# First layer's segment sums in pairs: products that alternate between two 32-column strips, then four adjacency units

## The chip, the cores and the metric

The program runs on one core of a Trainium2 chip. The metric is the device time of the whole program in microseconds (us). A core has TensorE (PE in the profile; PEld are its weight loads), VectorE (DVE), ScalarE (ACT), GpSimd (POOL) and SyncE (SP). Each takes its instructions in program order; they meet through semaphores, and data moves between HBM and the on-chip memory by DMA queues that several of them feed. Products land in PSUM, from where ACT or DVE copies them.

## The reference, cut to what matters

A stack of four graph layers over 6250 nodes (128 features) and 106250 edges, sorted by their target node. The first layer sums the 128 attributes of all edges that end in a node, joins the sum with the node's own features and puts both through a two-layer perceptron; a residual and a layer norm follow.

```
def _L0_gnn_ref(nodes, edge_attr, senders, receivers, W1, b1, W2, b2):
    agg = jax.ops.segment_sum(edge_attr, receivers, num_segments=N_NODES)
    x = jnp.concatenate([agg, nodes], axis=1)
    h = jax.nn.relu(x @ W1 + b1)
    return h @ W2 + b2
```

The second and third layers also sum, over the same edges, but rows of the node table: `segment_sum(x[src], dst, ...)`. The kernel does that with a dense adjacency matrix, which it builds during the first layer's segment sums and keeps in HBM. The fourth layer (attention) needs the sums of 16 further edge attributes by target; they are taken in the same pass as the first layer's.

## The kernel before

**Windows.** The 6250 nodes are cut into 250 windows (`NLW`) of 25 nodes. The edges of a window are a run of at most 512 consecutive rows, on 128 partitions with 4 rows each (`CH = 4`). A window's sums are 4 products on TensorE (line 1526): a 128x32 one-hot matrix (which edge belongs to which of the window's slots, `onehot_l`) is the stationary operand, 128 features of the edges (`packed[i]`, float32) are streamed. 4 more products (line 1529) stream 17 columns: a one and the 16 attributes (`ea_one`). In the trace each float32 product is two instructions. The output of window `i` of a group of four stands in PSUM partitions `32*i` to `32*i+31`, so the window uses the `i`-th strip of 32 columns of the array. Four windows (`LB = 4`) fill the 128 partitions of one PSUM bank; two banks (`ps_w`) alternate. ACT copies a full bank (`copy_agg`, line 1138), TensorE turns the copy (`turn_agg`, lines 1542 and 1543), DVE adds it to the table (lines 2210 and 2212).

**Adjacency units.** Beside the windows, TensorE makes the adjacency matrix. A block of 250 nodes is 50 products of 128x128 by 128x245 (float16, line 1517), grouped in 14 units: 11 of four products, 3 of two (`UNITS = (4,) * 11 + (2,) * 3`). A unit is called u0 to u13 below. Units alternate between two PSUM areas (`ps_k[n % 2]`): unit n may start only when ACT has copied unit n-2 (`pe.wait_ge(key_copied, ...)`, line 1514). Their operands are one-hot matrices that DVE makes in sets (lines 2162 and 2165; 2 units a set, the last set 4), with two buffers, so a set may be made only when the units of the set two before it are summed.

**Order on TensorE.** A double block is 8 windows. There are 31; the first 5 have no units beside them, 25 (d = 5 to 29) have the 14 units of one adjacency block each, then one more and two single windows follow. In a double block with units each window is followed by two units, until the 14 are spent (windows 0 to 6; the last has none); after windows 3 and 7 comes `turn_agg`:

```
for s in range(2):
    for i in range(LB):
        window(2 * LB * d + LB * s + i, ..., s, t, 2 * (LB * s + i))
    if not (first and s == 0):
        turn_agg(2 * d + s - 1, 1 - s)
```

**Order on ACT.** In a block ACT copies u0 to u13 (line 1157) from PSUM into one of two buffers, each of a whole block (`part_a`, named `wide` and `slices` in the trace). After every second unit it issues one of seven stores of the block before, out of the other buffer (`store_part`, line 1144, 437.5 KB each). Before u0 it waits until all seven stores out of the buffer that it is about to fill have landed. The seventh of them is issued only behind the last unit of the block just ended:

```
act.wait_ge(adj_stored[s], 16 * SL * v)
...
    act.activation(to[...], ps_k[n % 2][...], ACT.Copy).then_inc(key_copied, 1)
    if n % 2 and not (first and s == 0):
        store_part(t - 1, 1 - s, n // 2)
```

**Loads.** SP loads the 512 rows of a window (256 KB, line 678) and its 16 attributes (32 KB, line 682) into a ring of four (`RING = 4`). The load of window w waits until window w-4 is summed (`group_summed`, line 676). POOL then copies the 16 attributes beside the ones (`features`, line 975), which line 1529 waits for (`ea_ready`). During the first five double blocks POOL also issues indirect DMAs (line 959), one between each two windows.

**One-hots of the windows.** DVE makes the stationary operand of two windows at a time (`make_pair`, line 2202), in two buffers; pair q waits until pair q-2 is summed.

Of the kernel before, what the change touches and what calls it, by code (L numbers as in the profile page):

```python
# [13 lines left out]
P = 128  # L14
CH = 4
# [8 lines left out]
NSUM = 1 + EF  # L24
# [18 lines left out]
def gnn_stack(nc, t, out):  # L43
# [32 lines left out]
    NU = len(UNITS)  # L76
    LW = 25
    LO = 32
    NLW = N // LW
    LB = 4  # L80
    LBLOCKS = -(-NLW // LB)
    LPAIRS = NLW // 2
    DOUBLES = NLW // (2 * LB)
# [31 lines left out]
    with ctx:  # L115
# [9 lines left out]
        def dram(name, shape, dt=F32):  # L125
# [29 lines left out]
        packed = [rows[:, i, :, :].rearrange("p c f -> p (c f)")[:, 0:CH * P].rearrange("p (c f) -> p c f", f=P)  # L155
                  for i in range(RING)]
# [9 lines left out]
        ea_one = sb("ea_one", [P, RING, CH, NSUM])  # L166
# [7 lines left out]
        onehot_l = [sums_b[:, n * 2 * CH * LO:(n + 1) * 2 * CH * LO  # L174
                                                                                  ].rearrange("p (c n w) -> p c n w", n=2, w=LO) for n in range(2)]
# [133 lines left out]
        start = sb("start", [P, 16])  # L309
# [12 lines left out]
        ps_w = [ps[4 + n][:, 0:P + NSUM] for n in range(2)]  # L322
# [44 lines left out]
        ea_ready = sem("ea_ready")  # L367
# [27 lines left out]
        group_summed = sem("group_summed")  # L395
# [91 lines left out]
        def arrived0(i, v):  # L487

            return rows_loaded[i], 32 * (v + 1)
# [954 lines left out]
        def _(pe):  # L1444
# [11 lines left out]
            for n in range(2):  # L1456
                pe.wait_ge(prep_dve, n + 1)
                for c in range(CW):
                    for j in range(HJ):
                        mm = pe.transpose(ps[2 * n + c][:, HR * j:HR * (j + 1)],  # L1460
                                          lists_f[n][:, j, :].rearrange("r (p c) -> r c p", c=CW)[:, c, :], ident[0:HR, 0:HR])
# [4 lines left out]
            for k in range(2):  # L1466
                mm = pe.matmul(ps[3][0:1, WP * k:WP * (k + 1)], starts[:, 2, k:k + 1], ident[0:WP, 0:WP], start=True, stop=True)
# [41 lines left out]
            def unit(t, n):  # L1509

                at = sum(UNITS[0:n])
                j = max(j for j in range(len(SETS)) if SET_AT[j] <= at)
                pe.wait_ge(key_ready, len(SETS) * t + j + 1)
                pe.wait_ge(key_copied, NU * t + n + 1)
                for x in range(UNITS[n]):
                    g, i = divmod(at + x - SET_AT[j], 2)
                    mm = pe.matmul(ps_k[n % 2][:, x, :], row_1h[j % 2][:, g, :, i], key_1h[j % 2][:, g, :, i], start=True, stop=True)  # L1517
                mm.then_inc(key_summed, 1)

            def window(w, v, i, pair, s, t=None, n=0):  # L1520

                pe.wait_ge(onehot_ready, pair + 1)
                pe.wait_ge(*arrived0(i, v))
                to = ps_w[s][LO * i:LO * (i + 1), :]
                for c in range(CH):
                    pe.matmul(to[:, 0:P], onehot_l[i // 2][:, c, i % 2, :], packed[i][:, c, :], start=(c == 0), stop=(c == CH - 1))  # L1526
                pe.wait_ge(ea_ready, w + 1)
                for c in range(CH):
                    mm = pe.matmul(to[:, P:P + NSUM], onehot_l[i // 2][:, c, i % 2, :], ea_one[:, i, c, :],
                                   start=(c == 0), stop=(c == CH - 1))  # L1530
                mm.then_inc(group_summed, 1)
                if t is not None and n < NU:
                    unit(t, n)
                if t is not None and n + 1 < NU:
                    unit(t, n + 1)

            def turn_agg(b, s, n=P):

# [6 lines left out]
            def double_block(d, t=None, first=False, beside=None):  # L1545

                for s in range(2):
                    for i in range(LB):
                        window(2 * LB * d + LB * s + i, 2 * d + s, i, 4 * d + 2 * s + i // 2, s, t, 2 * (LB * s + i))
                    if not (first and s == 0):  # L1550
                        turn_agg(2 * d + s - 1, 1 - s)
                    if beside and s == 0:
                        beside()

            def segment_sums():

                double_block(0, first=True, beside=turn_edge_weights)
                double_block(1)
                turn_uncovered(2)
                double_block(2, beside=lambda: count_uncovered(2))  # L1560
                double_block(3)
                turn_uncovered(4)
                double_block(4, beside=lambda: count_uncovered(4))
                turn_slots()
                with pe.Fori(0, NP) as t:
                    double_block(t + BUILD_AT, t)
                with pe.Fori(BUILD_AT + NP, DOUBLES) as d:
                    double_block(d)
                for n in range(2):
                    window(NLW - 2 + n, 2 * DOUBLES, n, LPAIRS - 1, 0)  # L1570
                turn_agg(LBLOCKS - 2, 1)
                turn_agg(LBLOCKS - 1, 0, 2 * LO)
                pe.wait_ge(agg_added, LBLOCKS)
                pe.wait_ge(key_copied, 2 + NU * NP)
# [197 lines left out]
            for n, a in enumerate((begB[:, :], endB[:, :], *(meanB[:, h, :] for h in range(HEADS)))):  # L1772
                mm = pe.transpose(ps_m[0:TN, 64 + n * NT:64 + (n + 1) * NT], a, ident[0:NT, 0:NT])
# [1221 lines left out]
```

## Time and profile before

| | |
|---|---|
| time, median of 3 runs | 3248.39 us (3245.28 to 3255.02) |
| span of the profiled execution, first to last instruction | 3225.4 us |
| busy share of the span: PE / DVE / ACT / POOL | 75% / 48% / 26% / 45% |
| adjacency copies of ACT (line 1157) | 350, first at 156.04 us |
| first layer's segment products (lines 1526 and 1529) | from 56.5 to 640 us |

The profiled execution has no time of its own beside its span; the runs' median lies 23.0 us above the span, and that difference is taken as the launch and the end around it. The profile's times are counted from the span's start. A timeline row gives start, duration, engine, line, operation, output and inputs, shape of the first operand and how many instructions were merged; in square brackets how long the engine stood idle before it and what ended that. In the rows of stretches, each engine's busy time (and number of instructions) is followed by the granted TensorE clock (1.00 is 2.4 GHz, 0.50 is 1.2 GHz), the busy share of the DMA engines and GB/s.

### The profile page before, as it was taken

The numbers are of one execution on the slowest core, as the hardware profiler recorded it, in microseconds if no ns is written. First come the engines' busy times: TensorE is split into PE (matmuls) and PEld (weight loads), VectorE is DVE, ScalarE is ACT, GpSimd is POOL, SyncE is SP. The second block draws the span as 40 slices with busy tenths as digits, with TensorE's granted clock in tenths as the row PEclk, the third lists the DMA queues.
The fourth block names the chain that finished last, engine by engine and source line by source line (L and its number), as shares of the span: only waits on it lengthen the run. The fifth ranks groups of instructions, "written<-read, shape, count | busy, mean of one in ns | idle before, by whom it ended". The sixth has DMA issues, their size and how long they took to land.

```text
span 3225.4 us, 60495 instructions
## 1 busy us (share of the span) xinstructions
PE 2421.9 (75%) x17774; PEld 1951.3 (60%) x17775; DVE 1535.4 (48%) x3512; ACT 826.1 (26%) x1247; POOL 1435.4 (45%) x1502
## 2 busy tenths in 40 slices
PE   3799999899999944999969993999301077777765
PEld 2677777687788724888858881333101066666644
DVE  5677776433211274333343335888871033333367
ACT  0088888555000241000010001444111000000033
POOL 4522222123000031212224447777887777777775
PEclk9899999998999966999989995999755555555578
DMA  5589999823888527888779994444344344444411
GB/s 161 142 267 297 293 294 296 283 66 93 267 282 281 189 58 238 270 268 267 231 241 293 290 274 131 138 136 139 108 126 133 105 107 107 107 106 107 100 38 43
DMA packets 437649, 594.53 MB, mean 184 GB/s; under 512 B 156263, under 2 KB 286516, under 8 KB 437046
## 3 DMA queue, kind: packets, MB, share of 16 engines
q1 hardware_dynamic: 254379, 386.03, 39.5%
q10 hardware_dynamic: 132995, 132.97, 13.1%
q0 software_dynamic: 50208, 74.70, 9.5%
q8 instruction: 34, 0.56, 0.1%
q14 instruction: 33, 0.27, 0.0%
HBM read 460.05 MB, written 133.83 MB: 184 GB/s over the span
## 4 chain that ended last, share of the span: by engine, by line
PE 42%; POOL 26%; issue 11%; DMA 11%; ACT 4%; DVE 3%; SPq 1%; ACTq 1%; DVEq 0%; POOLq 0%
POOL rows L940 24%; PE ps L1646 23%; PE ps L1526 3%; DMA slices<-adjacency 3%; PE ps L1517 3%; PE ps L1587 2%; ACT wide L1157 2%; ACT slices L1157 2%; DMA x_rows<-yb 2%; PE ps L1801 1%; PE ps L1712 1%; PE ps L1713 1%; PE ps L1683 1%; DMA rows<-x_rows,src_i 1%; DMA adjacency<-wide 1%
## 5 line engine op out<-in xcount | busy, mean ns | idle before, releaser
L940 POOL DMA_INDIRECT rows<-x_rows,src_i x832 | 862.6, 1037 | 255.9 <-issue 248.2
L1646 PE MATMUL ps<-slices,wide 128*128 128x250 f16 x7350 | 827.7, 271 | 40.5 <-DMA slices<-adjacency 40.4
L1646 PEld LDWEIGHTS ps<-slices,wide 128*128 128x128 f16 x7350 | 715.8, 98 | 128.1 <-issue 22.6
L1587 PE MATMUL ps<-sums_b,rows 128*128 128x57 f32 x800 | 195.1, 423 | 263.9 <-DMA rows<-x_rows,src_i 188.8
L1587 PEld LDWEIGHTS ps<-sums_b,rows 128*128 128x128 f32 x800 | 178.2, 328 | 280.7 <-issue 165.9
L975 POOL TENSOR_TENSOR ea_one<-ea,ones 128x64 f32<-128x64 f32 x250 | 128.4, 514 | 406.2 <-DMA ea<-in_edge_attr 369.9
L1526 PE MATMUL ps<-rows,sums_b 128*32 128x128 f32 x2000 | 277.8, 285 | 13.6 <-DMA ea<-in_edge_attr 7.3
L2316 DVE TENSOR_TENSOR wide<-wide,ps 128x57 f32 x416 | 89.3, 215 | 381.4 <-PE ps L1587 352.5
L1587 PE MATMUL ps<-sums_b,slices 128*128 128x57 f32 x864 | 205.5, 418 | 70.7 <-DVE sums_b L2304 70.6
L1526 PEld LDWEIGHTS ps<-rows,sums_b 128*32 128x32 f32 x2000 | 205.4, 113 | 63.4 <-issue 49.4
L1587 PEld LDWEIGHTS ps<-sums_b,slices 128*128 128x128 f32 x864 | 196.5, 333 | 71.3 <-DVE sums_b L2304 71.0
L1412 ACT ACTIVATE hT<-ident,wloop 125x125 f32<-125x125 f32 x150 | 46.2, 387 | 700.4 <-DMA wloop<-loop_weight,end_i 700.4
L1157 ACT ACTIVATE wide<-ps 128x980 f16<-128x980 f32 (+1 forms) x182 | 195.3, 1173 | 52.4 <-PE ps L1517 31.0
L1157 ACT ACTIVATE slices<-ps 128x980 f16<-128x980 f32 (+1 forms) x168 | 180.2, 1174 | 37.1 <-DMA adjacency<-slices 19.0
L998 POOL MEMSET wide<- 128x6250 f32 x3 | 15.9, 5312 | 353.1 <-PE ps L1755 350.2
L1881 PE MATMUL ps<-slices 128*102 128x512 f16 x624 | 159.7, 393 | 7.6 <-DVE slices L2758 7.6
L1312 ACT ACTIVATE wide<-ps 128x1024 f16<-128x1024 f32 x104 | 106.5, 1024 | 210.4 <-PE ps L1903 207.1
L2449 DVE SCALAR_TENSOR_TENSOR wide<-ps,scale,wide 128x250 f32 (+1 forms) x75 | 35.8, 477 | 254.1 <-PE ps L1646 247.8
L2758 DVE TENSOR_SCALAR slices<-wide,slot_p 128x2048 f16<-128x2048 f16 x156 | 108.7, 753 | 55.0 <-ACT wide L1312 54.9
L2771 DVE SCALAR_TENSOR_TENSOR aT<-hT,seg_i,ps 102x1024 f16<-102x1024 uint8 x104 | 127.9, 1265 | 6.4 <-PE ps L1881 6.4
L1881 PEld LDWEIGHTS ps<-slices 128*102 128x102 f16 x624 | 71.2, 127 | 92.1 <-issue 55.8
L1517 PE MATMUL ps<-aT,sums_b 128*128 128x245 f16 x650 | 102.5, 276 | 29.9 <-ACT wide L1157 15.2
(379 smaller groups left out, 3530.3 us busy)
## 6 DMA issues: line engine op xcount, KB each, us to landing
slices<-adjacency SPq DMA_DIRECT2D x525, 437.5 KB, 5.3
rows<-in_edge_attr SPq DMA_DIRECT2D x250, 256.0 KB
adjacency<-wide ACTq DMA_DIRECT2D x91, 437.5 KB, 4.1
adjacency<-slices ACTq DMA_DIRECT2D x84, 437.5 KB, 3.8
x_of_edges<-rows SPq DMA_DIRECT2D x108, 256.0 KB, 2.2
slices<-x_of_edges ACTq DMA_DIRECT2D x108, 256.0 KB
rows<-x_rows,src_i POOLq DMA_INDIRECT x832
xb<-x_rows SPq DMA_DIRECT2D x100, 125.0 KB
```

The costliest lines, as they stand in the source:

```text
L940: pool.indirect_dma_start(out=packed[i][:, c, :], out_offset=None, in_=table, in_offset=bass.IndirectOffsetOnAxis(ap=rows_of, axis=0)).the ...
L975: pool.tensor_tensor(ea_one[:, i, :, 1:NSUM], ea[:, i, :, :], ones[:, 0:CH * EF].rearrange("p (c f) -> p c f", f=EF), ALU.mult).then_inc(e ...
L1157: act.activation(to[:, x:x + size, :, :], ps_k[n % 2][:, 0:size, :].rearrange("p x (q r) -> p x q r", r=WN), ACT.Copy).then_inc(key_copied, 1)
L1312: act.activation(low[:, s, SH * b:SH * (b + 1)], ps_s, ACT.Copy).then_inc(low_copied, 1)
L1517: mm = pe.matmul(ps_k[n % 2][:, x, :], row_1h[j % 2][:, g, :, i], key_1h[j % 2][:, g, :, i], start=True, stop=True)
L1526: pe.matmul(to[:, 0:P], onehot_l[i // 2][:, c, i % 2, :], packed[i][:, c, :], start=(c == 0), stop=(c == CH - 1))
L1587: mm = pe.matmul(ps_a[i][:, width * h:width * (h + 1)], of[:, n, :], weighted[:, i, n, :, :].rearrange("p h w -> p (h w)"), start=(c == 0) ...
L1646: mm = pe.matmul(ps_d[b], high_low[:, part, QS * s + q, :], slices[:, s, PN * q:PN * (q + 1)], start=(s == 0 and q == 0 and part == 0), st ...
L1881: mm = pe.matmul(ps_g[:, b, SQ * c:SQ * (c + 1)], tab_b[:, h, :, :, :].rearrange("p n h i -> p (n h i)"), lowT[:, s, h, SH * b + SQ * c:SH ...
L2316: v.tensor_tensor(acc, acc, part, ALU.add).then_inc(psum_free, 1)
L2758: op = v.tensor_scalar(lowT[:, s, k, :], low[:, s, :], slot_p[:, k:k + 1], None, ALU.is_equal)
L2771: v.scalar_tensor_tensor(picked[:, b, :], hi_b[:, s, SH * b:SH * (b + 1)], seg_i[0:QR, 0:1], ps_g[:, b, :], ALU.is_equal, ALU.mult).then_i ...
```

## The change

TensorE now takes the windows of one pair together. It waits for the loads of both, then issues the 4 products of line 1526 of both windows in turn (first of window i, first of window i+1, second of i, ...), so that consecutive products belong to different 32-column strips; then it waits until POOL has made both windows' attributes and does the same with the four products of 17 columns. Both windows are reported as summed at the last products. After the pair come up to four units instead of two after each window: u0 to u3, u4 to u7, u8 to u11, then u12 and u13. The number of products, their operands, the PSUM places, the other engines' programs and all buffers stay.

```diff
-            def window(w, v, i, pair, s, t=None, n=0):
+            def window_pair(w, v, i, pair, s, t=None, n=0):
 
+                two = (i, i + 1)
+                to = {x: ps_w[s][LO * x:LO * (x + 1), :] for x in two}
                 pe.wait_ge(onehot_ready, pair + 1)
-                pe.wait_ge(*arrived0(i, v))
-                to = ps_w[s][LO * i:LO * (i + 1), :]
+                for x in two:
+                    pe.wait_ge(*arrived0(x, v))
                 for c in range(CH):
-                    pe.matmul(to[:, 0:P], onehot_l[i // 2][:, c, i % 2, :], packed[i][:, c, :], start=(c == 0), stop=(c == CH - 1))
-                pe.wait_ge(ea_ready, w + 1)
+                    for x in two:
+                        pe.matmul(to[x][:, 0:P], onehot_l[i // 2][:, c, x % 2, :], packed[x][:, c, :],
+                                  start=(c == 0), stop=(c == CH - 1))
+                pe.wait_ge(ea_ready, w + 2)
                 for c in range(CH):
-                    mm = pe.matmul(to[:, P:P + NSUM], onehot_l[i // 2][:, c, i % 2, :], ea_one[:, i, c, :],
-                                   start=(c == 0), stop=(c == CH - 1))
-                mm.then_inc(group_summed, 1)
-                if t is not None and n < NU:
-                    unit(t, n)
-                if t is not None and n + 1 < NU:
-                    unit(t, n + 1)
+                    for x in two:
+                        mm = pe.matmul(to[x][:, P:P + NSUM], onehot_l[i // 2][:, c, x % 2, :], ea_one[:, x, c, :],
+                                       start=(c == 0), stop=(c == CH - 1))
+                        if c == CH - 1:
+                            mm.then_inc(group_summed, 1)
+                if t is not None:
+                    for m in range(n, min(n + 4, NU)):
+                        unit(t, m)
...
                 for s in range(2):
-                    for i in range(LB):
-                        window(2 * LB * d + LB * s + i, 2 * d + s, i, 4 * d + 2 * s + i // 2, s, t, 2 * (LB * s + i))
+                    for i in range(0, LB, 2):
+                        window_pair(2 * LB * d + LB * s + i, 2 * d + s, i, 4 * d + 2 * s + i // 2, s, t, 2 * (LB * s + i))
...
-                for n in range(2):
-                    window(NLW - 2 + n, 2 * DOUBLES, n, LPAIRS - 1, 0)
+                window_pair(NLW - 2, 2 * DOUBLES, 0, LPAIRS - 1, 0)
```

## Rows read from the trace of the kernel before

**Rows 1.** The page's first line.

```profile
span 3225.4 us, 60495 instructions
```

**Rows 2.** Stretches: the block loop, and 10 us of the front; columns as said above.

```profile
200.00:600.00 400.00, 373.45 (x3915) 299.13 (x3914) 284.91 (x431) 329.69 (x346) 91.89 (x172) 1.00 0.94 295
120.00:130.00 10.00, 9.33 (x92) 8.24 (x93) 3.56 (x9) 0.58 (x2) 3.71 (x8) 0.73 0.57 153
```

**Rows 3.** Chain of waits, 318 to 342 us, one block: start, duration, what.

```profile
318.62 3.72 DMA adjacency<-slices
...
325.56 0.99 PE ps L1526 x8
...
330.71 0.99 PE ps L1526 x8
...
335.40 0.99 PE ps L1526 x8
...
337.35 3.52 DMA adjacency<-wide
```

**Rows 4.** Timeline of ACT, the block before that: u0, u1-u2, u3, u4, u9-u10.

```profile
303.72 1.29 ACT L1157 ACTIVATE wide<-ps 128x980 f16<-128x980 f32 x1 [1.96 <-DMA adjacency<-wide]
...
304.87 2.41 ACT L1157 ACTIVATE wide<-ps 128x980 f16<-128x980 f32 x2
...
307.11 1.32 ACT L1157 ACTIVATE wide<-ps 128x980 f16<-128x980 f32 x1
308.64 1.29 ACT L1157 ACTIVATE wide<-ps 128x980 f16<-128x980 f32 x1 [0.21 <-PE ps L1517]
...
314.94 2.42 ACT L1157 ACTIVATE wide<-ps 128x980 f16<-128x980 f32 x2
```

**Rows 5.** Timeline of PE in that block: window 1, u2, u3, window 2.

```profile
303.96 1.06 PE L1526 MATMUL ps<-rows,sums_b 128*32 128x128 f32 x8
304.86 0.40 PE L1529 MATMUL ps<-ea_one,sums_b 128*32 128x17 f32 x8
305.20 0.62 PE L1517 MATMUL ps<-aT,sums_b 128*128 128x245 f16 x4
306.20 0.62 PE L1517 MATMUL ps<-aT,sums_b 128*128 128x245 f16 x4 [0.39 <-ACT wide L1157]
306.75 1.06 PE L1526 MATMUL ps<-rows,sums_b 128*32 128x128 f32 x8
```

**Rows 6.** Timeline of PE, 98 to 101 us: one window's end, the next without a unit between.

```profile
99.11 0.31 PE L1529 MATMUL ps<-ea_one,sums_b 128*32 128x17 f32 x5
99.24 0.30 PE L1526 MATMUL ps<-rows,sums_b 128*32 128x128 f32 x1
99.27 0.25 PE L1529 MATMUL ps<-ea_one,sums_b 128*32 128x17 f32 x3
99.37 0.93 PE L1526 MATMUL ps<-rows,sums_b 128*32 128x128 f32 x7
```

**Rows 7.** Chain of waits, 50 to 165 us: by line, then the loads of two windows.

```profile
by line: DMA ea<-in_edge_attr 16.9%; issue 16.7%; POOL slices L959 12.6%; PE ps L1526 10.7%; POOL ea_one L975 4.6%; PE ps L1529 4.3%; ACT wide L1157 4.2%; PE ps L1505 3.9%; SPq L678 2.2%; PE ps L1517 2.1%; SPq L676 1.9%; DVE slices L2185 1.
...
125.97 0.27 SPq L676
...
128.43 4.26 DMA ea<-in_edge_attr
```

**Rows 8.** Timeline of DVE in the block of rows 4: one set of unit operands.

```profile
307.08 0.69 DVE L2162 TENSOR_TENSOR sums_b<-iota_k,early_w 128x1024 f16<-128x1024 f16 x1 [1.12 <-PE ps L1517]
307.69 1.17 DVE L2165 TENSOR_TENSOR aT<-iota_k,early_w 128x1960 f16<-128x1960 f16 x1
```

**Rows 9.** Timeline of PE, 117 to 124 us: products after two gaps.

```profile
118.10 0.33 PE L1529 MATMUL ps<-ea_one,sums_b 128*32 128x17 f32 x5 [1.40 <-POOL ea_one L975]
...
120.67 0.61 PE L1529 MATMUL ps<-ea_one,sums_b 128*32 128x17 f32 x8 [0.77 <-POOL ea_one L975]
...
121.83 1.92 PE L1526 MATMUL ps<-rows,sums_b 128*32 128x128 f32 x8
```

## The prediction, made before the changed kernel was run

> **What bounds the kernel now.** I began with the page's first line, because the terms below are added to its span of 3225.4 us [rows 1]; the median of the runs, 3248.4, lies 23.0 above it. Then the stretch of 200 to 600 us, the block loop [rows 2]: TensorE is busy for 373 of 400 us at a granted clock of 1.00, which invites the reading that TensorE is the bound; but ACT (330 us) and the DMA engines (0.94) are nearly as full, so a share doesn't decide. The chain of waits does [rows 3]. One adjacency block goes from store to store, 337.35 - 318.62 = 18.73 us, and the chain in it is a loop: the seventh store of the old buffer must land (3.72 us) before ACT may copy u0 into it, ACT works through the units, and behind the last one it issues the next seventh store. The reader should count the products of line 1526 on that chain: three groups of eight in a block of eight windows. They are windows 2, 4 and 6, the first behind u3, u7 and u11. The other five run while ACT copies or waits for the store, and are on no path.
>
> Why windows 2, 4 and 6, the timelines of ACT and PE show. ACT copies at 2.41/2 = 1.2 us a unit, start to start (307.11 - 304.87)/2 = 1.12; only u3 to u4 takes 308.64 - 307.11 = 1.53 [rows 4]. On PE u3 starts at 306.20, as soon as u1 is copied; 0.55 later window 2 starts (306.75) [rows 5], which takes 305.20 - 303.96 = 1.24 as window 1 does, and 0.65 after it u4 can be copied: 0.55 + 1.24 + 0.65 = 2.44, and 306.20 + 2.44 = 308.64. ACT's two copies (u2, u3) cover 2.03 of that. So ACT is late by 0.41, and each 0.1 that stands longer between u3 and u4 is 0.1 more for the block. u7/u8 and u11/u12 are the same with windows 4 and 6.
>
> **The change part by part.** (1) The order. Behind u3, u7 and u11 stood one window; now a pair stands there. Windows 1, 3, 5 and 7, which move in beside them, were off the path, so taking them from their old places saves nothing while ACT's loop is the bound. With d = (time of a pair) - 1.24, the path of a block grows by 3d, and 25 blocks by 75d.
>
> (2) The alternation decides d. The trace has no two streams of 128 columns in two strips at once. The nearest rows: at the end of a window the first product of the next strip starts at 99.24, ahead of three small products of the old strip that stand before it in the program, and those keep their 0.03 us rhythm [rows 6]. So strips do run beside each other. Bounds: fully side by side a pair lasts as long as one window, d = 0; nothing makes it shorter, since each strip has a whole window's products to pass. One after the other, d = 1.24, which is 75 x 1.24 = +93 us. I take the value near rows 6, d = 0.1 (0.05 in each of the two groups for the second strip's later start): +7.5 us.
>
> The Trainium skill, page "TensorE: Matmul & The Clock Gate", section "Part 3: Packing small matmuls — row/col tiling", says that products start and end strictly in program order. In rows 6 one starts ahead of three older ones, so there the measurement decides. By the rule, since each float32 product is two instructions in one strip, the second strip could be used only from the second instruction on, nine steps of 0.11 instead of eight, d = 0.2, +15 instead of +7.5.
>
> (3) Two loads instead of one. A pair starts only when both windows' loads are there, and both ring places come free together. In rows 7 a window is reported at 125.97, the second window's last DMA is issued at 128.43 and lands 4.26 later: 6.7 us from release to both loads, 7.1 with POOL's copy. When places come free is read from rows 3, one period of 18.73 earlier: windows 4 and 6 end at 330.71 + 1.24 - 18.73 = 313.2 and 335.40 + 1.24 - 18.73 = 317.9. The pair behind u3 has the places of 317.9 and is wanted at 325.6, 7.7 later: enough. The first pair of a block is tighter: places of 313.2, loads there by 319.9 to 320.3; then pair and u0 (1.34 + 0.65) end at about 322.1, against ACT's start at 318.62 + 3.72 + 0.1 = 322.4. It fits by 0.3 to 0.4, which a landing somewhat later uses up. From below 0; from above 1 us a block (25 us), if loads wait for stores as the 3.5 to 3.7 us landings of rows 3 do. I take 0.2 a block: +5.
>
> (4) DVE. A set of operands is 0.69 + 1.17 = 1.86 us [rows 8]. Set 1 of the next block can be made from u13 on, which the store at 318.62 follows, and is wanted when u0 is copied, at 322.4 + 1.3 = 323.7; set 3 is made from u3 on and is wanted by u6, three copies later. Covered; without cover each set would cost its 1.86. The waits of PE hold nothing but PE's own queue, units and `turn_agg`; ACT, which waits for the units, is counted above. SP and POOL see the same order.
>
> (5) The clock. Now PE is idle only in short pieces. After the change four windows' worth of products lie side by side, about 4 x 1.14 = 4.6 us a block less PE time, and the idle time collects at the turn of a block: PE has nothing to do between u1 (about 322.5, by the times of (3)) and the copy of u0 (323.7), nor for most of the 1.1 us after u2. That is like the place in the front where a gap of 1.40 and one of 0.77 stand shortly before eight products that take 1.92 us instead of 1.06 [rows 9]; the stretch around it had a granted clock of 0.73, between 1.2 and 2.4 GHz [rows 2]. If it falls so in a block, the pair behind u3 takes about 1.0 more and u4 0.4 more: 1.4 us. From below 0, from above 25 x 1.4 = 35 us. I take one block in three: 8 x 1.4 = +11.
>
> The same page, section "HAM oscillation — how this bites in real kernels", has this mechanism: pauses between bursts put the engine back to half rate, and each burst pays again. Rows 9 agree (1.92 against 1.06).
>
> (6) Outside the loop, where the windows run without units, lines 1526 and 1529 are 10.7 + 4.3% of the chain from 50 to 165 us [rows 7], 17 us, of which alternation may take half, -8. But the same chain is mostly loads and POOL (16.9% and 12.6 + 4.6%), which a pair waits for twice; I take half of the gain, -4, bounds -8 to +8.
>
> Sum: 7.5 + 5 + 11 - 4 = +19.5 on 3225.4, that is 3245 for the span and, with the 23.0 around it, 3268 us.
>
> **The rivals.** *Nothing changes* (not slower): strips fully side by side, the clock holds, loads are in time. Then the chain has the same three windows' length per block, DMA landing included, and the small gain of the front remains: 3248 - 2 = 3246. For it: the clock is 1.00 through the loop; against it: the margins of 0.3 us and the idle piece at the turn. It decides from d below 0.05. *TensorE was the bound after all* (faster): if ACT's lateness of 0.41 behind u3, and the like behind u7, came from the sum of PE's work and not from the one window, a shorter sum would bring u4 and u8 on time, from the point where u3 to u4 on PE falls below the 2.03 that ACT's copies cover: 25 x 2 x 0.4 = -20, 3228. For it PE's 373 of 400 us; against it that u3 had waited 0.39 for ACT [rows 5], so PE had time to spare there. *The strips don't overlap*: +93 of (2), less the front's gain, 3340. Against it rows 6; for it, that those show small products only. *The clock falls in every block*: 35 instead of 11, 3292.
>
> **How the numbers follow.** Forecast (3255 to 3283) 0.47; nothing changes (3239 to 3257) 0.27; faster 0.10; clock in every block (3284 to 3305) 0.09; no overlap 0.07. A measurement of this kernel can tell about 0.3% (9.7 us) from no change. Faster: 0.10 and a little of "nothing changes", 0.13. Same: most of that rival and the forecast's lower edge, 0.29. Slower: the rest, 0.58. The range leaves out no overlap, most of faster and the clock's upper end: 3238 to 3296.
>
> **What would show it.** In the changed trace the chain of waits should still go store, u0, ..., store, with three pairs in each block. Step 1 is right if u3 to u4 on ACT takes 1.53 + d, and wrong if it falls to 1.12. Step 2: from the first product of a pair to the unit behind it 1.24 + d. Step 3: waits of PE for loads at a block's first pair. Step 5: a granted clock under 1.00 between 200 and 600 us, and products at twice their length behind the turn of a block. If the loop's stretch gets shorter by more than 10 us, the reading that only three windows count is wrong.

## The result and the profile after

The changed kernel takes 3312.3 us (median of 4 runs, 3298.9 to 3319.0) against 3246.8 for the kernel before; over all runs the ratio is estimated at 1.0194, 95% interval 1.0175 to 1.0214. It is slower, as forecast, but by 65 us and not by 20; 3312 lies outside the range of 3238 to 3296. Of the runs below, one execution of e14 and one of e15 fell into a slow state with a low clock and are left out of the ratios.

The page's first line of the changed kernel answers [rows 1], the stretch of the block loop answers [rows 2] (columns as there):

```profile
span 3297.3 us, 60320 instructions
```

```profile
200.00:600.00 400.00, 272.83 (x3431) 198.78 (x3428) 252.08 (x378) 284.90 (x301) 83.07 (x150) 0.88 0.81 259
```

In [rows 2] TensorE was busy for 373 us of these 400, at a clock of 1.00. Now it is 273 at 0.88, and ACT has 301 instructions instead of 346: TensorE's work has shrunk, and the loop runs slower. What TensorE and ACT wait for says why. These are the waits of the same stretch (engine, output, line, what it waits for: us in total, times, longest), first before, then after:

```profile
...
ACT wide L1157 <- DMA adjacency<-wide: 21.4, 9, 2.8
ACT slices L1157 <- DMA adjacency<-slices: 19.0, 8, 2.9
```

```profile
...
PE ps L1529 <- DMA ea<-in_edge_attr: 43.7, 17, 3.5
ACT wide L1157 <- DMA adjacency<-wide: 14.0, 4, 4.2
ACT slices L1157 <- DMA adjacency<-slices: 10.0, 3, 3.6
...
PE ps L1529 <- DVE sums_b L2206: 4.7, 3, 2.3
```

Before, PE has no wait for a load in the list, and what stops the loop once a block is ACT's wait for the store. After, PE waits for loads 17 times for 43.7 us. That is the front pair of nearly each block: in 23 of the 24 turns from block to block, PE waited 1.3 to 3.5 us there, in 20 of them for a load and in three (2.2 to 2.3 us) for DVE's one-hots of the windows (line 2206).

The timeline of ACT (columns as in [rows 4]) over two blocks of the changed kernel:

```profile
302.60 1.28 ACT L1157 ACTIVATE slices<-ps 128x980 f16<-128x980 f32 x1 [5.46 <-PE ps L1517]
...
309.01 1.28 ACT L1157 ACTIVATE slices<-ps 128x980 f16<-128x980 f32 x1 [1.61 <-PE ps L1517]
...
319.19 0.72 ACT L1157 ACTIVATE slices<-ps 128x490 f16<-128x490 f32 x1
...
324.85 1.28 ACT L1157 ACTIVATE wide<-ps 128x980 f16<-128x980 f32 x1 [4.80 <-PE ps L1517]
...
329.76 1.29 ACT L1157 ACTIVATE wide<-ps 128x980 f16<-128x980 f32 x1 [0.22 <-PE ps L1517]
```

The rows are u0, u4 and u13 of one block, then u0 and u4 of the next. A block goes from u0 to u0; it has a part from u0 to u13 and a turn from u13 to the next u0, here 324.85 - 319.19 = 5.66. u0 to u4 takes 6.41 in the first block and 4.91 in the second; in [rows 4] it was 308.64 - 303.72 = 4.92. The timeline of PE (as in [rows 5]) has the reason:

```profile
299.31 1.92 PE L1529 MATMUL ps<-rows,sums_b 128*32 128x128 f32 x16 [3.20 <-DMA ea<-in_edge_attr]
...
306.00 1.92 PE L1529 MATMUL ps<-rows,sums_b 128*32 128x128 f32 x16
...
312.25 1.07 PE L1529 MATMUL ps<-rows,sums_b 128*32 128x128 f32 x16
313.15 0.41 PE L1534 MATMUL ps<-ea_one,sums_b 128*32 128x17 f32 x16
313.49 1.07 PE L1517 MATMUL ps<-hT 128*128 128x245 f16 x8
...
318.75 0.27 PE L1548 MATMUL ps<-ident,xT 128*17 128x128 f32 x1
321.82 1.65 PE L1529 MATMUL ps<-rows,sums_b 128*32 128x128 f32 x16 [2.80 <-DMA ea<-in_edge_attr]
```

A pair at full clock lasts 313.49 - 312.25 = 1.24 us, exactly one window of [rows 5]: the second window costs nothing. Behind a wait of 3.20 us the same 16 products take 1.92 us, the 1.2 GHz level, and so does the pair behind u3 (306.00).

Where the 72 us between the two spans went (the means are over all 25 blocks of the ACT timeline, or 24 turns):

| | before | after | us in all | forecast |
|---|---|---|---|---|
| u0 to u13 | 15.12 | 15.88 | x25: +19 | +7.5 (strips), +11 (clock) |
| turn | 3.46 | 5.16 | x24: +41 | +5 (loads) |
| up to the first u0 | 156.0 | 159.9 | +4 | -4 |
| behind the last u13 | 2608.4 | 2616.5 | +8 | 0 |

The 41 us of the turns are not the loads' alone. In 17 of the 24 turns u0's copy waits for TensorE, and it starts 2.91 us after the front pair in the mean; behind a pair at full clock it is 1.90. The 17 x 1.0 = 17 us between them are the clock's. The other 24 us, 1.0 a turn, are what late loads and the store cost; in the remaining 7 turns u0's copy waits for the store.

The 8 us at the end are probably not the change's: the three kernels below that keep the old order of windows and units (e7, e8, e12) have 2611 to 2617 there.

### The profile page after: what moved, and what is told of

It reads as the page before. It is cut to its first block, busy times and chain, and to the rows that moved or that the text cites. A ratio compares the mean times of both kernels' runs of the same rounds, so it can differ in the third digit from the quotient of the medians.

```text
span 3297.3 us, 60320 instructions
## 1 busy us (share of the span) xinstructions
PE 2332.3 (71%) x17774; PEld 1850.7 (56%) x17775; DVE 1538.3 (47%) x3512; ACT 823.0 (25%) x1247; POOL 1430.7 (43%) x1502
## 4 chain that ended last, share of the span: by engine, by line
PE 40%; POOL 26%; DMA 12%; issue 11%; ACT 3%; SPq 3%; DVE 3%; ACTq 1%; DVEq 0%; POOLq 0%
POOL rows L940 24%; PE ps L1650 22%; DMA slices<-adjacency 3%; PE ps L1529 3%; DMA ea<-in_edge_attr 3%; PE ps L1517 2%; PE ps L1591 2%; DMA x_rows<-yb 2%; ACT wide L1157 1%; PE ps L1716 1%; PE ps L1805 1%; PE ps L1717 1%; PE ps L1687 1%; DMA rows<-x_rows,src_i 1%; ACT slices L1157 1%
## 5 line engine op out<-in xcount | busy, mean ns | idle before, releaser
L1529 PE MATMUL ps<-rows,sums_b 128*32 128x128 f32 x2000 | 172.3, 327 | 98.1 <-DMA ea<-in_edge_attr 82.3
L1529 PEld LDWEIGHTS ps<-rows,sums_b 128*32 128x32 f32 x2000 | 127.0, 130 | 132.0 <-issue 109.6
L1517 PE MATMUL ps<-aT,sums_b 128*128 128x245 f16 x650 | 110.3, 291 | 103.7 <-ACT wide L1157 54.7
L1517 PEld LDWEIGHTS ps<-aT,sums_b 128*128 128x128 f16 x650 | 51.5, 102 | 156.6 <-ACT wide L1157 78.4
## 6 DMA issues: line engine op xcount, KB each, us to landing
slices<-adjacency SPq DMA_DIRECT2D x525, 437.5 KB, 5.4
adjacency<-wide ACTq DMA_DIRECT2D x91, 437.5 KB, 4.2
adjacency<-slices ACTq DMA_DIRECT2D x84, 437.5 KB, 4.1
```

What stands on the lines that cost most here:

```text
L1529: pe.matmul(to[x][:, 0:P], onehot_l[i // 2][:, c, x % 2, :], packed[x][:, c, :], start=(c == 0), stop=(c == CH - 1))
```

## The experiments

All are compared with the kernel before, in runs on the same chip. P is the period of a block; the times are in us. "PE's waits" are those ahead of the windows' products in the 25 blocks, nearly all for loads (52 of the 59 us in the changed kernel, the rest for DVE's one-hots). P, its parts, the waits and the clock are of the one profiled execution. Most of these lie within some 10 us of the median time; that of before lies 20 us below it (see the 23.0 us near the end), that of after 13, so small differences in these columns aren't the medians' differences.

| | time | ratio, 95% interval | P | u0 to u13 | turn | PE's waits in the loop | clock, 200 to 600 |
|---|---|---|---|---|---|---|---|
| before | 3247 | | 18.58 | 15.12 | 3.46 | 0 | 1.00 |
| after | 3312.3 | 1.0175 to 1.0214 | 21.01 | 15.88 | 5.16 | 59 | 0.88 |
| e1_serial | 3318.1 | 1.0196 to 1.0237 | 21.57 | 17.53 | 4.05 | 13 | 0.92 |
| e2_offsets_ahead | 3286.5 | 1.0099 to 1.0149 | 20.43 | 16.19 | 4.23 | 10 | 0.91 |
| e3_filler | 3276.6 | 1.0065 to 1.0111 | 19.91 | 15.29 | 4.61 | 22 | 1.00 |
| e5_ahead_filler | 3263.2 | 1.0031 to 1.0061 | 19.66 | 15.18 | 4.48 | 0 | 1.00 |
| e10_half_loads | 3237.1 | 0.9963 to 0.9986 | 18.73 | 15.15 | 3.58 | 0 | 1.00 |
| e15_ahead_filler_early | 3245.3 | 0.9980 to 1.0006 | 18.86 | 15.14 | 3.72 | 3 | 1.00 |
| e9_after_ahead_early | 3244.5 | 0.9987 to 1.0014 | 19.18 | 15.34 | 3.83 | 43 | 0.95 |
| e14_units_first | 3290.8 | 1.0098 to 1.0152 | 20.54 | 15.67 | 4.85 | 49 | 0.91 |
| e13_units_first_all | 3272.8 | 1.0054 to 1.0094 | 20.18 | 15.21 | 4.97 | 54 | 0.92 |
| e7_before_ahead | 3256.8 | 1.0024 to 1.0051 | 19.40 | 15.22 | 4.18 | 0 | 0.99 |
| e8_before_early | 3225.4 | 0.9915 to 0.9963 | 18.13 | 15.12 | 3.01 | 0 | 1.00 |
| e12_before_early_turn | 3218.9 | 0.9893 to 0.9934 | 18.01 | 14.94 | 3.07 | 0 | 1.00 |

The theory after these profiles: (a) the loads of a pair come free together and land too late for the front pair of the next block; (b) PE's longer idle piece lets the clock fall; (c) two windows' loads issued together stretch the seventh store. The rival: the products themselves, or the order, cost the time.

**The products in turn or one window after the other.**

```diff
-                for c in range(CH):
-                    for x in two:
+                for x in two:
+                    for c in range(CH):
```

(in both product groups). Expected:

> The changed kernel with one edit: the products of a pair stand one window after the other instead of in turn; waits, reports and units stay. Theory A (the alternation does its work: a pair lasts 1.24 us like one window; the loss is at the turn of a block, from loads that come too late, and from clock falls): without it a pair lasts 2.48, each of the three pairs on the path of a block adds 1.24, u0 to u13 goes from 15.1 to 18.8 us, the clock stays at 1.00 as TensorE is fuller, and the time rises by some 30 to 90 us over the changed kernel, to 3340 to 3400. Rival (the strips don't matter, the four units in a row are the cost): 3312, u0 to u13 as in the changed kernel.

Missed: the time hardly moved. PE's timeline of this kernel shows one pair:

```profile
299.76 1.20 PE L1529 MATMUL ps<-rows,sums_b 128*32 128x128 f32 x13
300.70 0.27 PE L1534 MATMUL ps<-ea_one,sums_b 128*32 128x17 f32 x3
300.80 0.27 PE L1529 MATMUL ps<-rows,sums_b 128*32 128x128 f32 x1
...
301.46 1.06 PE L1517 MATMUL ps<-hT 128*128 128x245 f16 x8
```

It lasts 301.46 - 299.76 = 1.70 us, not 2 x 1.24: small products of the first window start (300.70) ahead of products of line 1529 that stand before them (300.80), in the other strip. So d is 0.46 without alternation and 0 with it, and u0 to u13 grows by the forecast's 3d: its shortest blocks take 16.5 instead of 15.1, and 3 x 0.46 = 1.4. The rule of the Trainium skill, page "TensorE: Matmul & The Clock Gate", section "Part 3: Packing small matmuls — row/col tiling", that products start strictly in program order, does not hold here: these rows decide. Of the 41 us that the longer blocks lose, the turns give back 27 (4.05 against 5.16, waits of 13 us against 59), as the loads have longer to land. That points to late loads, and not to the products, as the loss.

**Row offsets read before the wait.** In the changed kernel SP waits for a free place, then reads the window's row offset into a register, then issues the load.

```diff
+            def read_ahead(w):
+                for n in range(2):
+                    sp.reg_load(wins[n], win_at[0:1, bass.ds(w + n, 1)])
...
-                sp.reg_load(win, win_at[0:1, bass.ds(w, 1)])
-                at = sp.snap(win, min_val=0, max_val=E - GE)
+                at = sp.snap(wins[i % 2], min_val=0, max_val=E - GE)
...
                     load_window(RING * v + i, i)
+                    if i % 2:
+                        read_ahead(RING * v + i + 1)
```

> The changed kernel with one edit: SP reads the row offsets of the next two windows into registers before it waits for the pair, not between the report and the loads. Theory A (loads late at the turn of a block): the second window's last DMA is issued about 1.7 us after the report instead of up to 4.1, the stretch from u13 to the next u0 falls from 5.2 us in the mean towards 4.0, 24 x 1.2 = 29 us less, about 3283; the clock still falls in about half of the blocks (u0 to u13 of 16.5 there). Rival B (the clock alone is the loss, the loads only seem late because TensorE is slow): no change, 3312. Rival C (the landing under DMA load is the delay, not the issue): under 10 us less.

It took 26 us off, as Theory A had it. First why the loads were late, from the chain of waits of the changed kernel (start, duration, what):

```profile
313.31 0.29 PE ps L1534 x16
...
313.67 0.75 SPq L676
...
315.65 1.43 SPq L676
...
317.77 3.92 DMA ea<-in_edge_attr
...
321.82 1.61 PE ps L1529 x16
```

Released at 313.6, landed at 321.7: 8.1 us, where [rows 7] gave 6.7. The difference is in the two register reads, 0.75 + 1.43 = 2.18, where that chain had two of 0.27 (at 125.97, in [rows 7], and at 127.47); the last landing itself, 3.92, is shorter than the 4.26 there. Over the 24 turns of the changed kernel the front pair starts 8.3 us after the release in the median, in e2 5.9. Line 676 alone (min/median/max ns, 200 to 600 us), before and after:

```profile
L676 SPq TENSOR_LOAD <-ub x172: 264/987/1372, 199.2 to 597.7; - x172
```

```profile
L676 SPq TENSOR_LOAD <-ub x151: 265/544/1444, 200.6 to 599.9; - x151
```

So the slow reads are no product of the change: they were there before, and cost nothing, as one window at a time had time enough. What slows them isn't shown. The Trainium skill, page "Runtime: NRT & Kernel Launch", section "The ~15µs preamble/postamble breakdown", puts the register loads from HBM at a kernel's launch at about 1.3 us. No run here shows those; the reads of this loop, out of on-chip memory, take anything from 0.26 to 1.44. With the reads ahead the chain of e2 at the same place is a store, not a load:

```profile
311.68 5.08 DMA adjacency<-wide
```

and TensorE's waits fell from 59 to 10 us. But 23 of 25 blocks still have u0 to u13 over 15.6 (14 before this edit): the clock kept falling, now with waits for loads of 0.7 us at most. TensorE has done the front pair, u0 and u1 in time and then stands idle, as ACT waits for the store; the products of u2 and u3 behind that take 2.12 us, twice the 1.07 of u0 and u1:

```profile
318.21 2.12 PE L1525 MATMUL ps<-aT,sums_b 128*128 128x245 f16 x8 [3.10 <-ACT wide L1165]
```

That idle piece is 3.0 us in the median of the turns.

**Products that keep PE busy.** Products of the identity matrix whose result nobody reads: 8 ahead of a block's first pair, 4 ahead of u2, 2 ahead of u3.

```diff
+            def fill(k):
+                for _ in range(k):
+                    pe.matmul(ps[4][:, 2 * P:3 * P], ident[:, :], ident[:, :], start=True, stop=True)
```

> The changed kernel with products added whose results nobody reads (128x128 float32 of the identity: 8 before the first pair of a block, 4 before u2, 2 before u3), which keep TensorE at work where it would stand idle. Theory A (two causes, loads and clock): the clock stays at 1.00 through the block loop, u0 to u13 is 15.1 in every block (now 15.8 in the mean), 18 us less, and up to 10 more at the turn, where pair and u0 no longer run at half clock; the loads are as late as before, u13 to u0 stays over 4.3: 3280 to 3295. Rival B (the clock is the whole loss): back to 3247. Rival D (idle time is no cost): no change or slower by the added products.

The stretch of 200 to 600 us:

```profile
200.00:600.00 400.00, 318.38 (x4227) 254.01 (x4223) 266.66 (x400) 303.88 (x321) 90.44 (x160) 1.00 0.88 275
```

TensorE does more work, the clock stays at 1.00, and the program is 36 us faster (the traced executions differ by 21), more than the theory said: u0 to u13 gives (15.88 - 15.29) x 25 = 15, and the turn, too, is shorter (4.61), because the front pair itself ran at half rate after its wait. In the changed kernel it takes from 321.82 to u0's copy at 324.85, 3.03 us; at full clock (e15 below, 307.76 to 309.65) it is 1.89. The loss at the turn was loads and clock together.

**Both.** The edits of e2 and e3.

> Both edits together, offsets read ahead and added products. Theory A: the two causes add up; what is left of the loss of 65 us is under 20: 3250 to 3267, u0 to u13 15.1 in every block and u13 to u0 at 3.5 to 4.2 us. If one of the two alone explains the loss, this is as the better of the two single edits.

The time is as expected: no wait of PE before a pair is left, the clock is 1.00, one block of 25 is over 15.6, and 16 of the 65 us remain. The turn, 4.48, is longer than the 3.5 to 4.2 expected, and the chain of waits has the store there:

```profile
307.97 5.53 DMA adjacency<-wide
...
328.49 4.28 DMA adjacency<-slices
```

where [rows 3] had 3.72 and 3.52.

**Half the bytes of the loads.** To test (c): e5 with half of each window's rows loaded.

```diff
+                    sp.dma_start(packed[i][:, 0:CW, :], ea0[bass.ds(at, GE), :].rearrange("(p c) f -> p c f", c=CH)[:, 0:CW, :]
```

> The kernel with offsets read ahead and added products, and one edit more: after the first four windows only half of each window's rows is loaded (128 instead of 256 KB; the sums of the first layer are wrong by that). What is left of the loss there (16 us) sits in the stretch from u13 to the next u0, 4.5 us against 3.5 before, with no wait of TensorE for loads. Theory D (the two window loads that are now issued together stand beside the seventh store, whose landing takes 5.5 instead of 3.7 us): with half the bytes the landing is 3.7 or less, u13 to u0 3.5 or less, 24 x 1.0 = 24 us or more off: 3240 or below. Rival (something on ACT or TensorE at the turn): u13 to u0 stays 4.5, 3263.

The DMA issues of 200 to 600 us (KB each, median us from issue to landing), of e5 and then of this kernel:

```profile
adjacency<-slices ACTq DMA_DIRECT2D x72, 437.5 KB, 4.0
adjacency<-wide ACTq DMA_DIRECT2D x70, 437.5 KB, 4.1
```

```profile
adjacency<-slices ACTq DMA_DIRECT2D x75, 437.5 KB, 3.0
adjacency<-wide ACTq DMA_DIRECT2D x75, 437.5 KB, 3.0
```

Stores that were not touched land 1 us sooner, the turn is 3.58 in all blocks, set now by the added products, and the program is 26 us faster than e5. So the bytes of the loads are part of what a store's landing takes. That it is the pairs which stretch the seventh store is argued, not shown: in the mean of the turns it lands in 3.6 us in the trace of before, in 4.4 after, 4.6 in e5 and 3.3 here, but in 4.4 in e7 below, too, where the offsets are read ahead and the windows stay single. Half loads on the kernel before, which may gain there as well, were not run.

**The other way to relieve the store: issue it sooner.** Instead of behind every second unit, the seven stores go behind u0, u1, u3, u4, u6, u8 and u9.

```diff
-                    if n % 2 and not (first and s == 0):
-                        store_part(t - 1, 1 - s, n // 2)
+                    if n in STORE_AT and not (first and s == 0):
+                        store_part(t - 1, 1 - s, STORE_AT.index(n))
```

First on the kernel before:

> The kernel before with one edit: ACT issues the seven stores of the old buffer behind u0, u1, u3, u4, u6, u8 and u9, not behind u1, u3, ... u13. If the loop store, landing, u0, ..., u13, store is the bound of a block, as read from the chain, the wait of u0 for the seventh store goes (it is issued some 4.4 us before the next u0), u13 to u0 falls from 3.5 to 0.6 to 1.5 us, and the block is held by the DMA engines (0.94 x 18.6 = 17.5 us): 25 x 0.7 to 1.0 = 17 to 25 us less, 3222 to 3230. If the DMA queues were the bound all along, or the stores then hold up the window loads: no gain, 3247 or more.

The time was as expected, the turn was not: it stops at 3.01. The chain says why (a turn of this kernel, whose lines 1518, 1527 and 1543 are 1517, 1526 and 1542 of before):

```profile
315.00 0.55 PE ps L1518 x4
315.54 0.99 PE ps L1527 x8
...
316.77 0.26 PE ps L1543
...
317.14 0.99 PE ps L1527 x8
...
318.37 0.57 PE ps L1518 x4
```

Without the store, the turn is TensorE's: window 7, `turn_agg`, window 0, u0. Here the pair would help, and did: the first turn of the changed kernel, the only one with neither store nor late load, lasts 1.87, against 3.01 of before's first, about the length of one window less. That 1.1 us a block (27 us in all, an estimate from this one turn) is what the change had to gain; it lay behind the store.

Then on the change, with the offsets ahead:

> The changed kernel with offsets read ahead and the seven stores issued earlier (as in the run on the kernel before). Theory A and D: with no store landing on the loop, ACT goes on to the next block at once, the long idle piece of TensorE goes with it and the clock stays up; the block is held by ACT (15.1 + 0.6) or by DMA (17.5): 3222 to 3235, as the kernel before with this edit or better, since TensorE has 4.6 us a block less to do. If paired loads are still too late for the first pair: 3240 to 3260.

3244.5, the time of before, as the second case had it: 68 us off the change. But the turn is 3.83, not 1.9, and PE waits 43 us before pairs, 40 of them for loads, which the store no longer hides:

```profile
300.50 5.15 DMA ea<-in_edge_attr
...
318.95 5.61 DMA ea<-in_edge_attr
```

They land in 5.2 to 5.6 us instead of the 3.92 above, and the stores, too, land later than in the changed kernel (medians of 4.4 to 5.0 us against 4.1 to 4.2): with the stores moved, loads and stores seem to meet elsewhere.

**All three causes treated.** Offsets ahead, the added products, early stores; no work left out.

> The change with all three causes treated and no work left out: row offsets read ahead, unread products on TensorE, stores behind u0, u1, u3, u4, u6, u8 and u9. Theory (late loads, fallen clock and the stretched seventh store are all of the loss): u0 to u13 15.15 us, the turn down to the 3.6 us that the unread products themselves set in the run with half loads, period 18.75, that is (18.75 - 19.66) x 24 = -22 us on the 3263 of the run with offsets and products: 3241, 3234 to 3250, and no block with a fallen clock. Rival (moving the stores only makes room for loads that stay late, as the 42 us of TensorE's waits in the run with offsets and early stores suggest): turn 4.1 to 4.5, 3253 to 3263, with waits of TensorE before pairs of over 10 us.

It takes 3245.3 against 3247.4, no difference. In most turns the chain of waits holds no transfer (in five of the stretch of 200 to 600 us a load); the added products (line 1532) stand on it instead:

```profile
305.00 0.55 PE ps L1527 x4
...
305.77 1.91 PE ps L1532 x16
...
307.76 1.05 PE ps L1545 x16
```

Against before, 0 of the 65 us are left. But that doesn't make the three causes the whole of the loss, as the early stores alone took 20 us off the kernel before (e8). Like against like is e15 against e8, 3245.3 to 3225.4: about 20 us are left, 17 of them in the turns (3.72 against 3.01). So the three causes account for some 45 of the 65 us. What holds the rest is not separated: the added products stand for 1.91 us on the chain of a turn, but without them (e9) the clock was 0.95, and the front pair started as late after the release of its places (7.2 us in the median, 7.3 with them), as it waited for loads. Fewer products were not tried.

**Does before profit from the offsets ahead as well?** A control, on the kernel before.

> The kernel before with SP's row offsets read ahead of its waits, as a control. In the kernel before no load is on the path of a block, so the edit alone is worth nothing there: 3247, within 5 us. If it gains 10 us or more, the 26 us that it gained on the changed kernel were no cost of the change.

Missed: it is 11 us slower. PE waits for no load, as before; ACT's waits for stores grew, from 40.4 us in 17 to 61.7 in 20 (the traced executions differ by 24 us, the medians by 11, so half of that may be the short execution of before):

```profile
ACT slices L1165 <- DMA adjacency<-slices: 31.0, 10, 3.3
ACT wide L1165 <- DMA adjacency<-wide: 30.7, 10, 3.3
```

A load that nobody waits for, issued sooner, seems to have run beside the seventh store, which landed in 4.4 us in the mean instead of 3.6. So the gain of e2 belongs to the change's own lateness. And the edit has a cost of its own, which may be most of the 16 us that e5 had left.

**Units ahead of their pair.** If a pair stood behind its four units, its loads would have four units more to land.

```diff
+                if t is not None:
+                    for m in range(n, min(n + 4, NU)):
+                        unit(t, m)
                 two = (i, i + 1)
```

(The same lines leave their place behind the pair, and ACT's `copy_agg` moves with the pair.) The change with this alone, then with offsets ahead and early stores:

> The changed kernel with one edit in the order: the four units come ahead of their pair (u0 to u3, pair, u4 to u7, pair, ...; ACT copies the first four windows' sums one unit later to match). The first pair of a block is then wanted behind u3, about 7.6 us after its ring places come free, not about 5.3. Theory A (that pair's loads are too late at the turn): TensorE's waits for loads (59 us in the changed kernel) fall under 20, and the time by 20 to 40 us to 3272 to 3292; the clock still falls, as the idle piece at the turn stays. Rival (the four units in a row or the paired reports as such are the cost): 3312.

> The same order, with offsets read ahead and the stores issued earlier: every cost found so far is taken away. At the turn stay the last pair, turn_agg and u0: 1.24 + 0.3 + 0.65 = 2.2 us from u13 to u0; 15.1 + 2.2 = 17.3 a block, or the DMA engines' 17.5: 24 x 1.0 = 24 us under the kernel before, 3215 to 3230. If loads are still late or the clock falls: 3235 to 3260.

The first came in at the slow edge of its range, 3290.8, but not by its theory: TensorE's waits are 49 us and not under 20. The second missed both of its ranges. PE's timeline of it:

```profile
310.45 1.07 PE L1541 MATMUL ps<-rows,sums_b 128*32 128x128 f32 x16
311.35 0.41 PE L1546 MATMUL ps<-ea_one,sums_b 128*32 128x17 f32 x16
...
316.65 0.61 PE L1526 MATMUL ps<-aT,sums_b 128*128 128x245 f16 x4
319.24 1.07 PE L1541 MATMUL ps<-rows,sums_b 128*32 128x128 f32 x16 [1.98 <-DMA ea<-in_edge_attr]
```

The late pair is now the last one (319.24). Its places come free at the end of the second (311.7), and its units are spent at 317.2, 5.5 us later. u12 and u13 are half units, so somewhere in a block two pairs lie this close; the lateness moves to that place. The ring would explain it: with four places and pairs, half of it is released at once, and the other half lasts for four units at most. A longer ring was not tried.

**The best of these.** e8 with `turn_agg` ahead of the last window of each four:

```diff
                     for i in range(LB):
+                        if i == LB - 1 and not (first and s == 0):
+                            turn_agg(2 * d + s - 1, 1 - s)
                         window(2 * LB * d + LB * s + i, 2 * d + s, i, 4 * d + 2 * s + i // 2, s, t, 2 * (LB * s + i))
-                    if not (first and s == 0):
-                        turn_agg(2 * d + s - 1, 1 - s)
```

> The kernel before with the earlier stores, and turn_agg ahead of the last window of each four instead of behind it. With the earlier stores alone u13 to u0 is 3.0 us, which is TensorE's: window 7, turn_agg, window 0, u0. Now windows 7 and 0 stand next to each other in two strips, and two adjacent windows lasted 1.70 instead of 2.48 where their products stood in program order one window after the other: 0.8 less, and turn_agg leaves the turn, 0.2: block 18.1 - 0.7 to 1.0, 17 to 24 us under the 3225 of the earlier stores alone, unless the DMA engines hold it at 17.5: 3205 to 3215. If adjacent windows don't overlap there: 3220 to 3225.

3218.9, a ratio of 0.991: faster than both kernels, a little short of what was expected. The turn stayed (3.07); u0 to u13 fell to 14.94 instead. The turn of PE, with windows 7 and 0 side by side (lines as in e8):

```profile
316.29 1.06 PE L1527 MATMUL ps<-rows,sums_b 128*32 128x128 f32 x8
...
318.68 1.07 PE L1518 MATMUL ps<-hT 128*128 128x245 f16 x8
```

The two windows take 318.68 - 316.29 = 2.39 us, not the 1.70 that the expectation took from e1: where the products of 17 columns stand between them, they hardly overlap.

## Why the prediction was right or wrong

*The bound and step 1 (order)*: right within a block, not at the turn. From u0 on the chain counts only the pairs behind u3, u7 and, where the block ends with the store, u11. At a late turn it leaves the pair behind u7 for SP's reads and the load (the chain of 313.31 above) and comes back with the front pair and u0, a pair that the step had off the path. TensorE was busy 100 us less in the stretch (of which 13% of the blocks, 301 copies for 346, are simply not in it), and that bought nothing. In blocks with full clock u3 to u4 takes 1.53 to 1.55, the 1.53 + d of the forecast with d = 0. The rival "TensorE was the bound" is refuted.

*Step 2 (alternation)*: +7.5 forecast, 0 measured. Its lower bound was the right one; the rival "strips don't overlap" falls even for e1, where the products are not alternated.

*Step 3 (loads)*: this is the first of two steps that failed. Its place was right, the front pair of a block, and so was its sign, but 0.2 us a block became 1.0 (the 24 us of the turns that aren't the clock's), the upper end that it had given itself. Two things were missed. The 6.7 us from release to landing were taken from the front of the program, at a DMA share of 0.57 [rows 2], with register reads of 0.27 [rows 7]; in the loop, at 0.94, the same reads have a median of 0.99, as the row of line 676 of before shows, and the front pair started 8.3 us after the release. A margin of 0.3 us cannot be carried from a quiet stretch to a full one. Second, the seventh store's landing was held at its old 3.5 to 3.7, as if the two loads issued beside it cost it nothing; it took 4.4 in the mean.

*Step 4 (DVE)*: right for the operands of the units, for which the list of waits has none of PE's. But PE waited for DVE's one-hots of the windows (line 2206), which the step had not looked at: three times in 400 us, 4.7 us in all, the last row of the list of waits above.

*Step 5 (clock)*: this is the second step that failed, and its term is the larger miss. The mechanism was right, and so was the price within a block; but 11 us became about 36. In the blocks it is 19: 14 of 25 instead of 8, each 16.0 to 16.8 instead of 15.1, 1.4 in the mean as priced. The other 17 are at the turns, which the forecast had not charged: it added up a late pair and a fallen clock as two terms, while the pair that was waited for is itself one that runs at half rate (3.03 for 1.89). The count doesn't hang on step 3 alone. In e2, where the loads are nearly in time, 23 of 25 blocks fell, behind an idle piece of 3.0 us after u1 where the forecast had 1.2 (322.5 to 323.7). The rival "the clock falls in every block" with its 35 us was nearer in size, but 14 fell and not every one.

*Step 6 (outside the loop)*: -4 forecast, +4 measured up to the first u0. Probably a pair waiting for two loads cost more than the alternation saved; no run separates the two.

*The 23.0 us "around" the span*: wrong, with no harm to the difference. The profiled execution after took 3298.9 us for a span of 3297.3, so the surroundings are 1.6 us; in the timed runs of before they are 1.5 to 1.6. The profile of before is thus of an execution about 20 us shorter than the median and 10 shorter than the fastest timed one (3237). Where in it those 20 us lie isn't shown. The timed runs of before spread over 20 us and those of e8, with the early stores, over 2, which makes it likely that the store's landing in the loop varies between executions. That stays open.

## What to carry to other kernels

Two transfers that are released together and awaited together need the time of both, at the durations of the stretch in which they will run: read every piece of that path (register read, issue, landing) in the loaded stretch of the trace, not in a quiet one. Work that is taken off an engine that doesn't set the end collects as one longer idle piece, and here that cost clock and left the released time behind a store. Look first at what ends each turn of the loop: spreading the seven stores differently gained 20 us with no change on TensorE.

## What was not expected of the hardware

A register read by SP took 0.27 us in a quiet stretch and up to 1.44 us in the loop. Float32 products in two 32-column strips overlap fully when they alternate (16 instructions of 128 columns and 16 of 17 in 1.24 us, the time of 8 and 8), partly when all products of 128 columns stand ahead of those of 17 (1.70 instead of 2.48, e1), and hardly when one whole window stands behind the other (2.39, e12). A store of 437.5 KB took 2.5 to 6.9 us to land in the stretch of 200 to 600 us of these runs; with half the bytes of the loads the median went from 4.0 to 3.0.
